# A graph network's front end: x loaded behind the edge windows, its low part made by TensorE, GpSimd's edge work moved

**Profile.** How to read it: one execution, slowest core, us unless ns; L and a number is a source line. 1 busy time by engine, 2 the same in 40 slices (tenths; PEclk the granted TensorE clock), 3 DMA queues, 4 the chain that set the end, 5 groups by cost and what they waited for, 6 DMA issues and landing times.

```text
span 726.1 us, 18063 instructions
## 1 busy us (share of the span) xinstructions
PE 598.3 (82%) x5764; PEld 552.9 (76%) x5764; DVE 541.9 (75%) x1161; ACT 377.1 (52%) x1270; POOL 269.1 (37%) x265
## 2 busy tenths in 40 slices
PE   0044665999889999999998999889988998998895
PEld 0023554888888899898996889789978988997794
DVE  1498999999999745466887497786786678688742
ACT  0617121666666566523335766557655654765552
POOL 5430000000000000000000687777777777777771
PEclk9998555799999999999999999999999999999998
DMA  4201000000000120004112111221122122111211
GB/s 116 57 0 39 0 0 14 31 12 16 13 15 15 41 79 1 1 22 136 64 58 67 46 41 46 59 56 47 50 54 54 47 54 54 50 51 51 57 49 29
DMA packets 25995, 30.72 MB, mean 42 GB/s; under 512 B 7042, under 2 KB 21619, under 8 KB 25946
## 3 DMA queue, kind: packets, MB, share of 16 engines
q0 software_dynamic: 7136, 14.49, 7.8%
q1 hardware_dynamic: 17513, 15.17, 6.8%
q10 hardware_dynamic: 1296, 0.42, 0.3%
HBM read 20.70 MB, written 9.36 MB: 41 GB/s over the span
## 4 chain that ended last, share of the span: by engine, by line
POOL 30%; PE 28%; issue 20%; DVE 15%; SPq 2%; DMA 2%; DVEq 1%; ACT 1%; PEldq 0%; POOLq 0%; ACTq 0%
POOL big L675 30%; PE ps L1657 9%; PE ps L1544 4%; DVE pairs L1095 4%; PE ps L1668 2%; DVE big L1067 2%; SPq L481 2%; DVE big L1020 1%; PE ps L1642 1%; PE ps L1643 1%; PE ps L1735 1%; PE ps L1607 1%; DVE big L1000 1%; DVE big L987 1%; DVE slots L1126 1%
## 5 line engine op out<-in xcount | busy, mean ns | idle before, releaser
L768 ACT ACTIVATE big<-ps 125x125 f32<-125x125 f32 (+3 forms) x864 | 265.7, 374 | 107.7 <-PE ps L1571 43.7
L675 POOL DMA_INDIRECT big<-y_table,big x216 | 241.9, 1120 | 125.9 <-issue 125.9
L1713 PE MATMUL ps<-big,x_sb 125*128 125x125 f32 x650 | 125.4, 275 | 0.0
L612 POOL IOTA big<- 128x256 f16 (+4 forms) x6 | 4.7, 802 | 298.3 <-PE ps L1657 298.0
L1713 PEld LDWEIGHTS ps<-big,x_sb 125*128 125x128 f32 x650 | 97.6, 190 | 3.6
L1711 PE MATMUL ps<-big 125*128 125x250 f16 x338 | 91.6, 271 | 6.3 <-ACT big L768 6.3
L1697 PE MATMUL ps<-big 128*128 128x250 f16 x338 | 93.6, 280 | 0.6 <-ACT features L768 0.6
L1095 DVE TENSOR_TENSOR pairs<-slots 128x3584 bf16<-128x3584 f16 (+1 forms) x50 | 92.2, 1886 | 1.6 <-issue 1.5
L1712 PE MATMUL ps<-big 125*128 125x250 f16 x338 | 90.8, 269 | 0.0
L1657 PEld LDWEIGHTS ps<-pairs,big 125*125 (+1 forms) x625 | 69.4, 137 | 8.6 <-issue 3.9
L1698 PE MATMUL ps<-big 128*128 128x125 f16 x338 | 74.6, 221 | 0.0
(11 more groups left out here) (193 smaller groups left out, 987.3 us busy)
## 6 DMA issues: line engine op xcount, KB each, us to landing
y_table<-features SPq DMA_DIRECT2D x25, 187.5 KB
big<-y_table,big POOLq DMA_INDIRECT x216
x_sb<-in_x SPq DMA_DIRECT2D x1, 1562.5 KB
means_dram<-slots SPq DMA_DIRECT2D x25, 62.5 KB
out<-big SPq DMA_DIRECT2D x12, 125.0 KB
pairs<-means_dram SPq DMA_DIRECT2D x1, 687.5 KB
slots_dram<-slots SPq DMA_DIRECT2D x1, 650.0 KB, 3.2
big<-slots_dram SPq DMA_DIRECT2D x1, 650.0 KB, 4.1
```

The costliest lines, as they stand in the source:

```text
L675: pool.indirect_dma_start(out=feat_t[:, u, j * F:(j + 1) * F], out_offset=None, in_=y_table, in_offset=bass.IndirectOffsetOnAxis(ap=idx_t[ ...
L768: copy = lambda o, a: nc.scalar.activation(o, a, ACT.Copy)
L1713: mm(ps[:, FULL:FULL + P], x1_self[:, u, :] if first else x_sb[:, b - 1, :], a1[:, at, :], start=first, stop=last).then_inc(block_used, 1)
```

**Starting point.**

| what | before |
|---|---|
| time, median of 3 (us) | 726.34 (725.54 to 727.31) |
| profiled execution: time, span (us) | 727.74, 726.1 |
| busy: PE, DVE, ACT, POOL (us) | 598.3, 541.9, 377.1, 269.1 |
| DMA while x loads alone, 4 to 8 us: busy tenths, GB/s | 3, 101 to 109 |
| first edge step of VectorE (L985) starts | 27.58 |
| marks (L1000) start | 43.17 |
| flag written (L1048) | 67.92 |
| first record of the sort (L1060) starts | 70.42 |
| first one-hot of the blocks (L1095) starts | 125.09 |

**Task.**

```
h = relu(x @ W_self1 + mean_agg(x) @ W_neigh1 + b1)        # 128 -> 150
h = h @ W_self2 + mean_agg(h) @ W_neigh2 + b2              # 150 -> 128
x = layernorm(x + h)
msgs[e] = x[src[e]] @ W[type[e]].T * (type == 1 ? (w[e] + 1) / 2 : 1)
out = relu(batchnorm(segment_sum(msgs, dst) + x))
x = layernorm(x + out)
```

**Modification.** The load of x is issued after SyncE's window loads, as one of 112 and one of 13 partitions. ScalarE converts x after its two edge steps instead of before them. The low part of x is made inside the fast path: TensorE adds x (f32, by the identity) and minus the high part (f16) in two alternating PSUM banks, in seven pieces, ahead of the sort, and ScalarE scales each piece out. GpSimd clears the buckets and makes its last iota before it waits for the windows, and makes the row numbers (`tripled`, `rel_row`) once VectorE has its numbers; its comparison of the next destination becomes one `not_equal` and one multiply on VectorE. VectorE's waits for the low part and the row numbers ahead of the flag are gone; the other path waits for the row numbers instead.

```diff
@@ sync
             sp.dma_start(sampled_i, dst_samples.rearrange("(p c) -> p c", p=P)).then_inc(DST_IN, 16)
-            sp.dma_start(x_sb[:], x.rearrange("(t p) f -> p t f", p=P)).then_inc(X_IN, 16)
             window_loads(sp, 0, 0, WINDOW_SHARES[0])
+            x_rows = x.rearrange("(t p) f -> p t f", p=P)
+            for first, end in ((0, SPREAD), (SPREAD, P)):
+                sp.dma_start(x_sb[first:end], x_rows[first:end]).then_inc(X_IN, 16)
@@ gpsimd
             window_loads(pool, 2, WINDOW_SHARES[1], TILES)
+            nc.gpsimd.memset(buckets, 0.0).then_inc(buckets_cleared, 1)
+            iota(place_iota, [[1, PLACES], [0, 2]], base=1).then_inc(ident_made, 1)
             windows_landed(pool)
-            nc.gpsimd.tensor_tensor(next_step, win_next, win_dst, ALU.subtract).then_inc(next_compared, 1)
-            pool.wait_ge(high_ready, 1)
-            nc.gpsimd.tensor_tensor(x_low.rearrange("p (t f) -> p t f", f=F), x_sb[:], xhl[:, :, 0:F],
-                                    ALU.subtract).then_inc(low_made, 1)
+            pool.wait_ge(numbers_ready, 1)
             nc.gpsimd.tensor_scalar(tripled, win_src, R, None, ALU.mult).then_inc(tripled_made, 1)
             pool.wait_ge(tripled_made, 1)
             nc.gpsimd.tensor_tensor(rel_row, tripled, win_typ, ALU.add).then_inc(rows_made, 1)
-            nc.gpsimd.memset(buckets, 0.0).then_inc(buckets_cleared, 1)
-            iota(place_iota, [[1, PLACES], [0, 2]], base=1).then_inc(ident_made, 1)
@@ scalar
             window_loads(act, 1, WINDOW_SHARES[0], WINDOW_SHARES[1])
-            act.wait_ge(X_IN, 16)
-            act.wait_ge(consts, 1)
-            nc.scalar.activation(xhl[:, :, 0:F], x_sb[:], ACT.Copy).then_inc(high_ready, 1)
             windows_landed(act)
             nc.scalar.activation(src_1, win_src, ACT.Copy, bias=2.0 * P + 1.0).then_inc(src_shifted, 1)
             nc.scalar.activation(half_w, win_w, ACT.Copy, bias=0.5, scale=0.5).then_inc(weights_halved, 1)
+            act.wait_ge(X_IN, 32)
+            act.wait_ge(consts, 1)
+            nc.scalar.activation(xhl[:, :, 0:F], x_sb[:], ACT.Copy).then_inc(high_ready, 1)
...
-                act.wait_ge(low_made, 1)
-                nc.scalar.activation(xhl[:, :, F:2 * F], x_low.rearrange("p (t f) -> p t f", f=F), ACT.Copy,
-                                     scale=LOW).then_inc(pairs_ready, 1)
+                for c, (first, end) in enumerate(LOW_PARTS):
+                    act.wait_ge(low_built, c + 1)
+                    nc.scalar.activation(
+                        xhl[:, first:end, F:2 * F],
+                        bank(5 + c % 2, 0, (end - first) * F)[0:P, :].rearrange("p (t f) -> p t f", f=F),
+                        ACT.Copy, scale=LOW).then_inc(low_kept, 1)
+                act.wait_ge(low_kept, len(LOW_PARTS))
+                act.sem_inc(pairs_ready, 1)
@@ vector
             V.tensor_tensor(dst_1, win_dst, tile_1, ALU.add)
+            V.tensor_tensor(next_differs, win_next, win_dst, ALU.not_equal)
             step(V.tensor_scalar(src_hi, src_hi, 2.0 - ROUND, None, ALU.add))
-            dve.wait_ge(next_compared, 1)
-            step(V.scalar_tensor_tensor(out=is_self, in0=next_step, scalar=0.0, in1=is_self, op0=ALU.not_equal, op1=ALU.mult))
+            step(V.tensor_tensor(is_self, is_self, next_differs, ALU.mult))
...
-            dve.wait_ge(low_made, 1)
-            dve.wait_ge(rows_made, 1)
             dve.wait_ge(flag_parts, 1)
@@ tensor, fast path, ahead of the sort
+                pe.wait_ge(high_ready, 1)
+                for c, (first, end) in enumerate(LOW_PARTS):
+                    if c > 1:
+                        pe.wait_ge(low_kept, c - 1)
+                    low_bank = bank(5 + c % 2, 0, (end - first) * F)[0:P, :]
+                    mm(low_bank, ident[0:P, 0:P], x_sb[:, first:end, :].rearrange("p t f -> p (t f)"), start=True, stop=False)
+                    mm(low_bank, minus_h[0:P, 0:P], xhl[:, first:end, 0:F], start=False, stop=True).then_inc(low_built, 1)
```

More of the change, by code:

```diff
@@ L51 @@
 SAMPLE_STRIDE = 17
+SPREAD = 112
 def gnn_block(nc, x, edges, edge_rows, dst_samples, ew, w_self1, w_neigh1, b1, w_self2, w_neigh2, b2,
@@ L207, in gnn_block @@
         src_hi, src_1, dst_1, tile_1, in_tile, is_self, half_w, scale = (cut([ROWS, COLS]) for _ in range(8))
-        next_step, tripled, rel_row = (cut([ROWS, COLS], I32) for _ in range(3))
+        next_differs = cut([ROWS, COLS])
+        tripled, rel_row = (cut([ROWS, COLS], I32) for _ in range(2))
         cut = pairs()
@@ L224, in gnn_block @@
         slots_saved_part = slots()([RANKS, SLOT_WORDS])
-        x_low = pairs()([P, TILES * F])
         cut = slots()
@@ L311, in gnn_block @@
         limits_checked, limits_summed = sem("limits_checked"), sem("limits_summed")
-        next_compared, src_shifted, weights_halved = sem("next_compared"), sem("src_shifted"), sem("weights_halved")
-        low_made, rows_made, tripled_made = sem("low_made"), sem("rows_made"), sem("tripled_made")
+        src_shifted, weights_halved = sem("src_shifted"), sem("weights_halved")
+        low_built, low_kept = sem("low_built"), sem("low_kept")
+        rows_made, tripled_made = sem("rows_made"), sem("tripled_made")
         same_found, prefixes_kept = sem("same_found"), sem("prefixes_kept")
@@ L499, in gnn_block @@
         TILE_HALVES = ((0, 13), (13, TILES))
+        LOW_PARTS = [(t, min(t + 4, TILES)) for t in range(0, TILES, 4)]
         @block.sync
@@ L582, in _ @@
                 sp.wait_ge(rank_kept, 1)
+                sp.wait_ge(rows_made, 1)
                 sp.dma_start(g_src_i[:], src.rearrange("(p c) -> p c", p=P)).then_inc(EDGES_IN, 16)
@@ L686, in _ @@
                 pool.wait_ge(rank_kept, 1)
+                pool.wait_ge(rows_made, 1)
                 nc.gpsimd.iota(g_node_iota[:], pattern=[[1, N]], base=0, channel_multiplier=0,
@@ L906, in _ @@
                 act.wait_ge(rank_kept, 1)
+                act.wait_ge(rows_made, 1)
                 def feed(layer, rows):
@@ L1370, in _ @@
                 dve.wait_ge(rank_kept, 1)
+                dve.wait_ge(rows_made, 1)
                 steps = [0]
@@ L1454, in _ @@
                 V.tensor_tensor(g_mean_sb[:], sums, inv_bc, ALU.mult).then_inc(any_mean_ready, 1)
-                dve.wait_ge(X_IN, 16)
+                dve.wait_ge(X_IN, 32)
                 dve.wait_ge(W_IN, 16 * 9)
@@ L1753, in _ @@
                 pe.wait_ge(rank_kept, 1)
+                pe.wait_ge(rows_made, 1)
                 mm = nc.tensor.matmul
```

**After the run.** The kernel now needs 1.3% less time.

| what | before | after |
|---|---|---|
| time, median (us) | 725.94 (724.68 to 727.31, 4 runs) | 715.59 (712.98 to 719.68, 4 runs) |
| ratio to before, 95% interval | | 0.9868 (0.9826 to 0.9909) |
| profiled execution: time, span (us) | 727.74, 726.1 | 714.71, 713.0 |
| first edge step of VectorE starts | 27.58 | 19.59 |
| marks start | 43.17 | 27.40 |

The changed kernel is 10.35 us faster by the medians. The table is best read as a running lead of the kernel after over the kernel before: 8.0 us at the first edge step, 15.8 at the marks, 11.8 at the products and at the first record, 8.1 at the blocks, 8.25 at the first gather.

A forecast was written before the change was run, and what follows sets the result against it. The prediction took the front, from sampled destinations to sort, as one chain whose gains move all later stages forward unless a slack is used up. It summed 726.3 - 7.7 - 6 + about 1.8 = 713.8 us, range 709.5 to 718.5.

The forecast's parts named there:

- Windows in earlier: Front of the kernel: with x behind them on SyncE, the windows land at about 19.8 us, about 7.7 us gained.
- VectorE beside GpSimd: First edge step to marks: without GpSimd's work beside it, 15.6 us should become about 9.5, 6 us gained.
- x behind the windows: Ahead of the prefix copy: x loads in 7 us from about 18, ScalarE's checks end just in time, 0 to 1 lost.
- the prediction's way to a slower kernel: Front and sort: ScalarE's checks about 12 us late, half-clock low part stalls sort 8 us; about 733 us, slower chance 0.02.
- The low part ahead of the sort: TensorE before the sort: 7 to 8 us at full clock, twice that at 0.50, mostly covered; 0 to 3 us lost.
- GpSimd's row numbers: Start of the sort: they now run beside VectorE's first records, 0 to 1 us lost.

**Why the prediction was right in the total and off in its terms.**

It forecast 713.8 us with a range of 709.5 to 718.5; 715.59 us was measured, 10.35 us below before. The main cause is that VectorE reaches the edge marks 15.8 us earlier, at 27.40 instead of 43.17 us. Two effects make this up: the edge windows land 8.0 us earlier, and VectorE's stretch from there to the marks is 7.8 us shorter. Two new waits take nearly half of it back, so that 8.1 us are left when the adjacency blocks begin.

**Windows in earlier: the size was right, the reason was one of two.** The prediction expected 7.7 us because x would no longer stand ahead of the window loads on SyncE. The windows were in 8.0 us earlier (VectorE's first edge step at 19.59 instead of 27.58 us). The order does suffice for that: with x behind the windows in one load of 125 partitions they were in just as early (19.48 us). But it isn't needed. What held SyncE was that the load ahead was slow: in one load of 125 partitions x kept three tenths of the DMA engines busy at 108 GB/s, in 112 partitions nine tenths at 232 to 315 GB/s. With x loaded first, but in 112 and 13 partitions, the changed kernel's edges started at 19.56 us. In the kernel before, this cut of the load and nothing else moved them to 20.07 us, and it took 717.94 us in place of 725.79. So the wider load, by itself, is worth 7.85 us, three quarters of the whole gain. The prediction gave the cut no gain of its own in front of the windows. Either the width or the order clears the queue; the order is the dearer of the two, because it also delays x. All the rest of the change together brings 2.35 us more by the medians, with overlapping intervals.

**VectorE beside GpSimd: right, and larger than forecast.** Expected were 6 us from the removal of GpSimd's work beside VectorE; the stretch from the first edge step to the marks fell from 15.59 to 7.81 us, that is 7.8. With the load of x cut and this work left in place it stayed at 15.63 us. Beside the rounding step (6.23 to 0.39 us) four others fell by 0.6 to 1.0 us each: the first comparison 1.85 to 0.96, the addition behind the rounding step 1.56 to 0.97, the multiply for self edges (now another instruction) 1.66 to 0.63, the last step ahead of the marks 1.32 to 0.28. The added comparison cost 0.94 us, not the 1.5 allowed for it. The change also took something back: its iota on GpSimd now runs beside the first edge step, which grew from 0.58 to 1.34 us. A GpSimd subtraction of 4.15 us, put back beside these steps in a kernel without the checks of x, made one VectorE step take 4.58 us in place of 0.96 and delayed the marks by 3.64 us. That the two exclude each other is also what the Trainium skill says in "SBUF — State Buffer", section "SBUF: two separate sides".

**x behind the windows: mis-sized.** The prediction allowed 0 to 1 us; it cost 3.91, as a wait of VectorE for ScalarE's prefix copies. It had taken 7 us for the load of x, by scaling 108 GB/s to all engines and rounding up; the load took 10.4 us, from 18.6 to 29.0 us, and in its last 3.5 us the engines were nine tenths busy while they moved only 68 to 185 GB/s. Behind it ScalarE needs 2.87 us to convert, twice 2.95 us to check and about 2.5 us for two weights, which the prediction didn't name, before it copies the prefixes that VectorE wants. And VectorE wanted them earlier: it began the marks at 27.40 us, not at the 29.3 that the prediction's own gains give. In the changed kernel with x loaded first the wait was gone and the products started 3.98 us earlier; without the two checks of x they started 4.01 us earlier. With x behind the windows in one load of 125 partitions the wait grew to 10.23 us and the kernel took 720.83 us. That last kernel is the first half of the prediction's way to a slower kernel, which had ScalarE's checks about 12 us late and a stall of 8 us in the sort beside it. The delay came, as the wait of 10.23 us. The stall was 2.4 us, with TensorE at half clock for only part of the low part (0.50 granted from 66.2 to 70 us, full from there on), and the two gains outweighed both.

**The low part ahead of the sort: mis-sized.** 0 to 3 us were allowed; from the first record to the first one-hot the stretch grew by 3.75 us (54.67 to 58.42). TensorE's own time was foreseen well: 7 to 8 us at the full clock and twice that at half were forecast, and it took 9.6 us, about half of them at the lower clock level (0.50 granted, full from 65.7 us on). What was too low is the time set against VectorE's lead, since the two ends were left out. VectorE's four records ahead lasted 8.9 us, but TensorE began the low part 1.4 us after the first of them and sorted for 1.1 us behind it before VectorE could go on; so VectorE waited 3.28 us. The first record itself took 1.73 us instead of 1.36 beside GpSimd's row numbers, within the 0 to 1 us that were foreseen. With six of the seven pieces placed between the sorted tiles the wait was gone and the stretch took 55.06 us.

**What stays open.** By these terms 8.1 us should remain, and the first gather of GpSimd does come 8.25 us earlier. The medians differ by 10.35 us. The 2 us between lie behind the first gather. In one profile each, that last stage took 323.0 and 322.7 us in the two kernels that kept GpSimd's former work, and 318.2 to 321.3 in the six that had the change; its 216 gathers alone took 241.9 and 241.5 us against 238.8 to 240.5. That points to the change, but the times of one kernel differ by as much (6.7 us over four runs of the changed kernel), and no run shows a cause.

So the agreement of the total is partly luck. The prediction's own terms, 7.7 and 6 gained and 1.8 lost, give 714.4 us and not the 713.8 written. The measured terms, 15.8 gained and 7.7 lost, would give 717.8, still inside the range but near its end. Two losses that were put too low were made good by a gain put too low and by a remainder that wasn't in the sum.

**What to carry to other kernels.**

Ask first how many DMA engines a load keeps busy: here a load of 125 partitions at three tenths of them held back what its engine issued behind it, and cutting it into 112 and 13 partitions was worth 7.85 us without any reordering. Moving a load behind others moves its readers too: here ScalarE's conversion and checks of x came to end last, and 3.9 us were given back. Work taken off a crowded engine is better spread over the new engine's slack than put as one block ahead of the stage that waits for it: spread, the low part of x cost 0.4 us up to the blocks, in one block 3.75.

**What was not expected of the hardware.**

The clock granted to TensorE in the sort was 0.50, its lower level, in the kernel before (72 to 90 us) and in the change (80 to 115 us). With the f32 pieces of the low part placed between the sorted tiles it was 0.84 on the mean from 80 to 112 us. This is the row of that kernel (stretch, length, busy us and count of TensorE, its weight loads, VectorE, ScalarE and GpSimd, then granted clock, DMA share, GB/s):

```profile
80.00:112.00 32.00, 20.44 (x279) 15.06 (x279) 32.00 (x40) 8.21 (x51) 0.00 (x0) 0.84 0.00 0
```

TensorE had much the same share of busy time there as in the change (20.44 of 32 us against 21.95 of 35), at the higher clock and with the low part's work added. What in these pieces kept the clock up was not tried. VectorE was busy throughout the stretch, and from the first record to the blocks it took 55.06 us, against 54.67 in the kernel before at the lower clock: the higher clock gained it nothing.
